# Attention scores computed twice per head, with row maxima carried as operand rows, in a fused vision-text block

### What does this kernel compute?

```python
q, k, v = (qkv[0], qkv[1], qkv[2])
scores = jnp.einsum('bhqd,bhkd->bhqk', q, k) / math.sqrt(Hd)
rel = jnp.abs(pos[None, :] - pos[:, None]).astype(jnp.float32)
bias = -slopes[:, None, None] * rel
probs = jax.nn.softmax(scores + bias[None], axis=-1)
out = jnp.einsum('bhqk,bhkd->bhqd', probs, v)
...
h = h + _L0_attn_ref(_layernorm(h, axis=-1), ...)
h = h + _L0_ffn_ref(_layernorm(h, axis=-1), ...)
```

### What does the change do?

Scores are made twice. In the first pass they are made by queries, as before, and VectorE only takes each row's maximum (with distances added). GpSimd splits four heads' maxima into three bf16 parts, TensorE turns them into rows, and a DMA writes the rows into the query operand. In the second pass the scores are made by keys (108 operand rows: 96 products, 9 for the linear part of the distances, 3 for the maxima); a further matmul with a triangular table corrects the diagonal block, where the sign of the distance changes. ScalarE's exponential then writes from PSUM straight into `probsT`. The transposes of `probs` and both copies out of them are gone. The maximum pass runs four head pairs ahead of the exponential pass. Six of eight PSUM banks form three double slots, shared by both passes in the order of `UNITS`; the general products have two banks in place of three. The schedule of the general products over the steps is new (`GENERAL`), the first layer norm of image n+2 is made in iteration n, and the operand parts are made in two halves and loaded in four groups of heads instead of two.

```diff
+GENERAL = {
+    0: [("y2", "late"), ("pv3", "prev")],
+    1: [("v01", "own"), ("v2", "own"), ("otok3", "prev"), ("mt1", "own")],
+    2: [("xt0", "next"), ("xt1", "next"), ("qk0", "next"), ("ont1", "prev")],
+    3: [("qk1", "next"), ("proj0", "prev"), ("proj1", "prev")],
+    4: [("qk2", "next")],
+    5: [("pv0", "own"), ("mt2", "own")],
+    6: [("x2t0", "prev"), ("x2t1", "prev"), ("otok0", "own"), ("qk3", "next")],
+    7: [("ffn0", "prev"), ("ffn1", "prev")],
+    8: [("ffn2", "prev"), ("ffn3", "prev")],
+    9: [("pv1", "own"), ("mt3", "own")],
+    10: [("otok1", "own"), ("ffn4", "prev")],
+    11: [("ont0", "own"), ("ffn5", "prev")],
+    12: [("ffn6", "prev"), ("ffn7", "prev")],
+    13: [("pv2", "own"), ("mt0", "next")],
+    14: [("otok2", "own"), ("y0", "prev")],
+    15: [("y1", "prev")],
+}
...
+UNITS = [[("max", 0, 0), ("exp", 0, 1), ("max", 1, 2)],
+         [("exp", 1, 0), ("max", 2, 1), ("exp", 2, 2)]]
+LEAD = 4
...
+def max_of(it, p):
+    if p < PAIRS - LEAD:
+        return (it, p + LEAD) if has("own", it) else None
+    return (it + 1, p + LEAD - PAIRS) if has("next", it) else None
+def exp_of(it, p):
+    return (it, p) if has("own", it) else None
...
+        slot = [psum(f"slot{k}", [P, 2, 512]) for k in range(3)]
+        bank = [psum(f"bank{k}", [P, 512]) for k in range(BANKS)]
...
+            def load_max(name, g, it):
+                step_taken(sp, name, it)
+                sp.dma_start(q_aug[KLIN:KMAX, 4 * g:4 * g + 4, :],
+                             max_rows[:, g % 2, :]).then_inc(max_loaded[g], 16)
...
+            def split_maxima(n, g):
+                maxima_done(pool, n, g)
+                k, done = g % 2, n * (4 * GROUPS) + 4 * g
+                parts = max_parts[:, k, :, :, :]
+                pool.tensor_copy(parts[:, :, 0, :], row_max[:, k, :, :]).then_inc(max_step, 1)
+                wait_alone(pool, max_step, done + 1)
+                pool.tensor_tensor(max_rest[:, k, :, :], row_max[:, k, :, :], parts[:, :, 0, :],
+                                   ALU.subtract).then_inc(max_step, 1)
+                wait_alone(pool, max_step, done + 2)
+                pool.tensor_copy(parts[:, :, 1, :], max_rest[:, k, :, :]).then_inc(max_step, 1)
+                wait_alone(pool, max_step, done + 3)
+                pool.tensor_tensor(parts[:, :, 2, :], max_rest[:, k, :, :], parts[:, :, 1, :],
+                                   ALU.subtract).then_inc(max_step, 1)
...
+            def exps(b, p, t, k, second):
+                act.wait_ge(scored[k], slot_uses(b, p, second) + 1)
+                for i in range(2):
+                    h = 2 * p + i
+                    last = act.activation(probsT[0:rows(t), h % RING, t, :], slot[k][0:rows(t), i, 0:S], ACT.Exp,
+                                          scale=slope(h))
+                last.then_inc(emptied[k], 1)
...
-            def exps(b, h):
-                for t in range(NT):
-                    act.wait_ge(scores_taken, b * (NT * H) + NT * h + t + 1)
-                    if t == 0 and not (isinstance(b, int) and b == 0 and h < 2):
-                        two = lagged(b, h, 2)
-                        for u in (1, 2):
-                            k, n = turn(*two, u)
-                            act.wait_ge(turned[k], n)
-                    act.activation(probs[0:rows(t), h % 2, t, :], nscore[0:rows(t), h % 2, t, :], ACT.Exp,
-                                   bias=nmax[0:rows(t), h % 2, t:t + 1], scale=-1.0).then_inc(probs_ready, 1)
...
-            def take_turned(b, h, u):
-                k, n = turn(b, h, u)
-                act.wait_ge(turned[k], n)
-                act.activation(probsT[0:rows(u), h % RING, u, :], turn_ps[k][0:rows(u), 0:S],
-                               ACT.Copy).then_inc(turned_taken[k], 1)
...
-            def bias_and_max(b, h, tiles):
-                for t in tiles:
-                    wait_alone(dve, scores_ready, b * (NT * H) + NT * h + t + 1)
-                    if t == 0 and not (isinstance(b, int) and b == 0 and h < 2):
-                        wait_alone(dve, probs_ready, b * (NT * H) + NT * (h - 1))
-                    dve.tensor_tensor_reduce(nscore[0:rows(t), h % 2, t, :],
-                                             score_ps[t][0:rows(t), 0:S],
-                                             dist[0:rows(t), (2 - t) * P:(2 - t) * P + S],
-                                             -slope(h), 3.0e38, ALU.add, ALU.min,
-                                             nmax[0:rows(t), h % 2, t:t + 1]).then_inc(scores_taken, 1)
+            def maxima(n, p, t, k, second):
+                if p % 2 == 0 and t == 0 and not (isinstance(n, int) and n == 0 and p < 4):
+                    wait_alone(dve, max_step, n * (4 * GROUPS) + (4 * (p // 2) - 4))
+                wait_alone(dve, scored[k], slot_uses_max(n, p, second) + 1)
+                for i in range(2):
+                    at = 2 * (p % 2) + i
+                    last = dve.tensor_tensor_reduce(biased[0:rows(t), t, i, :], slot[k][0:rows(t), i, 0:S],
+                                                    dist[0:rows(t), (2 - t) * P:(2 - t) * P + S], 1.0, -3.0e38, ALU.add,
+                                                    ALU.max, row_max[0:rows(t), (p // 2) % 2, t, at:at + 1])
+                last.then_inc(emptied[k], 1)
...
-            def scores(b, h):
-                for half in range(2):
-                    if h == HALF * half:
-                        pe.wait_ge(aug_loaded[half], b * 192 + 192)
-                for t in range(NT):
-                    n = NT * h + t
-                    if not (isinstance(b, int) and b == 0 and h == 0):
-                        pe.wait_ge(scores_taken, b * (NT * H) + n - 2)
-                    pe.matmul(score_ps[t][0:rows(t), 0:S], q_aug[:, h, t * P:t * P + rows(t)], k_aug[:, h, :],
-                              start=True, stop=True).then_inc(scores_ready, 1)
-            def transpose_probs(b, h, tiles):
-                pe.wait_ge(probs_ready, b * (NT * H) + NT * (h + 1))
-                for u in tiles:
-                    k, n = turn(b, h, u)
-                    if not (isinstance(b, int) and b == 0 and NT * h + u < 2):
-                        pe.wait_ge(turned_taken[k], n - 1)
-                    for t in range(NT):
-                        last = pe.transpose(turn_ps[k][0:rows(u), t * P:t * P + rows(t)],
-                                            probs[0:rows(t), h % 2, t, u * P:u * P + rows(u)],
-                                            ident[0:rows(t), 0:rows(t)])
-                    last.then_inc(turned[k], 1)
...
+            def scores(it, p, second):
+                for what, t, k in UNITS[second]:
+                    got = max_of(it, p) if what == "max" else exp_of(it, p)
+                    if not got:
+                        continue
+                    n, q = got
+                    g, first = q // 2, q % 2 == 0 and t == 0
+                    if first and what == "max":
+                        wait_alone(pe, aug_loaded[g], n * 192 + 192)
+                    if first and what == "exp":
+                        wait_alone(pe, max_loaded[g], n * 16 + 16)
+                    uses = slot_uses(it, p, second)
+                    if not (isinstance(uses, int) and uses == 0):
+                        wait_alone(pe, emptied[k], uses)
+                    here = slice(t * P, t * P + rows(t))
+                    for i in range(2):
+                        h = 2 * q + i
+                        if what == "max":
+                            lhs, rhs = q_aug[0:KPROD, h, here], k_aug[0:KPROD, h, :]
+                        else:
+                            lhs, rhs = k_aug[0:KMAX, h, here], q_aug[0:KMAX, h, :]
+                        last = pe.matmul(slot[k][0:rows(t), i, 0:S], lhs, rhs, start=True, stop=(what == "max"))
+                    for i in range(2 if what == "exp" else 0):
+                        last = pe.matmul(slot[k][0:rows(t), i, here], ident_bf[0:rows(t), 0:rows(t)],
+                                         diagonal[0:rows(t), 0:rows(t)], start=False, stop=True)
+                    last.then_inc(scored[k], 1)
...
+            def maxima_rows(name, n, g, it):
+                wait_alone(pe, max_step, n * (4 * GROUPS) + 4 * (g + 1))
+                def fn(ps):
+                    for t in range(NT):
+                        last = pe.matmul(ps[0:12, t * P:t * P + rows(t)],
+                                         max_parts[0:rows(t), g % 2, t, :, :].rearrange("p c h -> p (c h)"),
+                                         ident_bf[0:rows(t), 0:rows(t)], start=True, stop=True)
+                    return last
+                fill(name, it, fn)
...
```

More of the change, by code:

```diff
@@ L86, in parts_of, with has @@
     return tuple(p for p, on in here if on)
+def has(part, it):
+    return part in parts_of(it)
 def uses_in(k, it, before=None):
@@ L367, in body @@
+            def body(it):
+                nxt = it + 1
+                if has("own", it):
```

(44 more changed lines are left out.)

748 lines of the change are left out of this document (385 added, 363 removed).

### What did one profiled run look like?

The page is one execution under the profiler, slowest core; times in us unless marked ns, Lnnn a source line. Parts: engine busy times, 40 slices in busy tenths (PEclk is TensorE's granted clock), DMA queues, the critical chain, the costliest instruction groups (busy, mean ns, idle before and its releaser), DMA issues.

```text
span 1920.3 us, 54787 instructions
## 1 busy us (share of the span) xinstructions
PE 1810.2 (94%) x15222; PEld 1531.7 (80%) x15222; DVE 1595.7 (83%) x5228; ACT 1486.6 (77%) x3297; POOL 751.6 (39%) x528
## 2 busy tenths in 40 slices
PE   1679999999999999999999999999999999999995
PEld 1458888888888888888888888888888888888875
DVE  4788888888888888888888888888888888888872
ACT  1368888888888888888888888888888888888871
POOL 3223333444433344443334444333444443344312
PEclk9589999999999999999999999999999999999997
DMA  3432223333322333332333333233333323333200
GB/s 95 61 44 59 55 54 67 58 62 63 65 54 53 67 58 62 63 65 55 53 67 58 62 63 64 54 54 67 58 62 63 64 55 54 67 58 63 53 17 15
DMA packets 150221, 112.01 MB, mean 58 GB/s; under 512 B 16468, under 2 KB 145542, under 8 KB 150182
## 3 DMA queue, kind: packets, MB, share of 16 engines
q1 hardware_dynamic: 150182, 111.53, 32.5%
HBM read 22.50 MB, written 10.91 MB: 17 GB/s over the span
## 4 chain that ended last, share of the span: by engine, by line
PE 63%; DVE 15%; issue 11%; ACT 8%; DVEq 1%; POOL 1%; ACTq 1%; SPq 0%; DMA 0%; POOLq 0%
PE bank L948 25%; PE turn_ps L909 18%; PE bank L927 9%; PE score_ps L899 8%; ACT probs L522 5%; DVE nscore L697 4%; DVE xn L716 2%; DVE probsT L751 2%; PE bank L958 2%; ACT probsT L509 2%; DVE stats L705 2%; PE bank L939 2%; ACT x2T_high L504 1%; DVE nmax L697 1%; DVE v_sb L722 1%
## 5 line engine op out<-in xcount | busy, mean ns | idle before, releaser
L697 DVE CUSTOM_DVE_ANT_0 nscore<-score_ps,dist 128x333 f32<-128x333 f32 (+1 forms) x1536 | 724.2, 496 | 66.5 <-PE score_ps L899 62.4
L522 ACT ACTIVATE probs<-nscore,nmax 128x333 f32<-128x333 f32 (+1 forms) x1536 | 763.1, 564 | 18.3 <-DVE nmax L697 18.3
L509 ACT ACTIVATE probsT<-turn_ps 128x333 f32<-128x333 f32 (+1 forms) x1024 | 453.6, 446 | 308.4 <-PE turn_ps L909 300.3
L909 PE MATMUL turn_ps<-ident,probs 128*128 128x128 f32 (+3 forms) x4608 | 671.3, 267 | 12.2 <-ACT probsT L509 8.7
L909 PEld LDWEIGHTS turn_ps<-ident,probs 128*128 128x128 f32 (+3 forms) x4608 | 549.1, 144 | 141.0 <-ACT probs L522 69.7
L899 PE MATMUL score_ps<-k_aug,q_aug 96*128 96x333 bf16 (+1 forms) x1536 | 308.3, 308 | 25.4 <-DMA k_aug<-qk_parts 16.2
L751 DVE COPY probsT<-turn_ps 128x333 f32<-128x333 f32 x512 | 255.5, 499 | 7.9 <-PE turn_ps L909 7.6
L425 POOL TENSOR_SCALAR var_eps<-moments 128x3 f32<-128x3 f32 x64 | 15.4, 240 | 610.3 <-DVE moments L709 610.3
L433 POOL TENSOR_TENSOR act_T_low<-relu_T,act_T_high 128x666 fp32r<-128x666 f32 x128 | 207.3, 1619 | 102.1 <-DVE act_T_high L817 102.1
L927 PE MATMUL bank<-probsT,v_sb 128*32 128x333 f32 (+1 forms) x3072 | 242.2, 447 | 0.0
L948 PE MATMUL bank<-w2T,act_T_high 128*128 128x256 f32 (+1 forms) x768 | 194.5, 292 | 5.6 <-POOL act_T_low L433 5.6
(11 more groups left out here) (114 smaller groups left out, 3084.9 us busy)
## 6 DMA issues: line engine op xcount, KB each, us to landing
q_aug<-qk_parts SPq DMA_DIRECT2D x384, 83.2 KB, 3.5
k_aug<-qk_parts SPq DMA_DIRECT2D x384, 83.2 KB, 4.1
h_old<-h_bias SPq DMA_DIRECT2D x32, 384.0 KB, 2.6
imgA<-x_dram SPq DMA_DIRECT2D x32, 256.0 KB
out_dram<-x SPq DMA_DIRECT2D x32, 256.0 KB
imgB<-x_dram SPq DMA_DIRECT2D x32, 128.0 KB
imgB<-x_dram SPq DMA_DIRECT2D x32, 112.0 KB
h_new<-txt_dram SPq DMA_DIRECT2D x32, 77.0 KB
```

The costliest lines, as they stand in the source:

```text
L509: act.activation(probsT[0:rows(u), h % RING, u, :], turn_ps[k][0:rows(u), 0:S], ACT.Copy).then_inc(turned_taken[k], 1)
L522: act.activation(probs[0:rows(t), h % 2, t, :], nscore[0:rows(t), h % 2, t, :], ACT.Exp, bias=nmax[0:rows(t), h % 2, t:t + 1], scale=-1.0) ...
L697: dve.tensor_tensor_reduce(nscore[0:rows(t), h % 2, t, :], score_ps[t][0:rows(t), 0:S], dist[0:rows(t), (2 - t) * P:(2 - t) * P + S], -slo ...
L909: last = pe.transpose(turn_ps[k][0:rows(u), t * P:t * P + rows(t)], probs[0:rows(t), h % 2, t, u * P:u * P + rows(u)], ident[0:rows(t), 0: ...
```

### How fast was the old version?

| | before |
|---|---|
| time, median of 3 runs (range) | 1919.31 us (1919.09 to 1919.37) |
| profiled execution, its own time (span) | 1920.3 us |
| PE (TensorE matmul) busy | 1810.2 us (94%) |
| DVE (VectorE) busy | 1595.7 us (83%) |
| ACT (ScalarE) busy | 1486.6 us (77%) |
| POOL (GpSimd) busy | 751.6 us (39%) |
| chain that ended last, by engine | PE 63%, DVE 15%, issue 11%, ACT 8% |

### Did it help?

Change in run time: +9.9%.

The changed kernel took 2108.55 us (median of 4 runs, 2108.02 to 2108.99) against 1919.34 us beside it: 1.0985 times as long, 95% interval 1.097 to 1.1001.

The account below looks back on a forecast made before the run. TensorE's stream was taken to set the time: roughly 1,620 us of work, 110 us of earlier idle and 40 us of new stalls gave 1,770 us, 8 in 10 between 1,660 and 1,890 us, chance of faster 0.84.

Parts of the forecast that it names:

- the stalls: TensorE waiting on other engines and banks: one to three us per image, 30 to 100 us in all, 40 us in the sum.
- the token transposes ahead of the first query block: Both stand in one step, so TensorE waits there for ScalarE and VectorE; no separate size, counted in the new stalls.
- the stretch around layer norm: VectorE has maxima, high and middle parts and three 757 ns normalizations in two short steps; no separate stall size.
- two banks in place of three: General results share two PSUM banks instead of three, expected to hand back part of the saving; no separate size.
- Neither binds on average: VectorE loses 255.5 us of copies, ScalarE 453.6 us, so neither was expected to set the time on average.
- the work: On TensorE: net loss of about 190 us, leaving it the longest engine at about 1,620 us of work.
- the removed transposes: On TensorE: the 4608 f32 transposes of the probabilities go, taking out 671.3 us.
- the added score matmuls: On TensorE: 1536 more score matmuls, priced by the existing ones at 308.3 us.
- corrections: On TensorE: 1536 diagonal corrections of at most 128 columns, about 105 ns each or less, some 140 us.
- turned maxima: On TensorE: 384 small matmuls that turn the maxima, some 35 us.
- The rival: TensorE waits 7 us or more per image, eating the whole saving: about 1,960 us; chance of slower 0.14.
- The late loads: Within the slower case: loads of maxima and keys arrive late, with waits of 7 us or more per image.

### Why was the prediction wrong?

**The main cause.** The change made TensorE's work shorter, but left TensorE waiting several times in every image, and at two of these waits its clock mostly fell to half. Its idle time grew from 110.1 to 334.7 us. With the same matmuls ordered so that these waits are nearly gone, the kernel took 1880.8 us instead of 2108.6, and beat the kernel before (1919 us).

**The sum, as the runs give it.** TensorE's busy time at nearly full clock can be read from that last version: 1716.4 us for the same 14,070 matmuls, mean clock 0.978 where the kernel before had 0.981. Against the 1810.2 us of the kernel before, the work is 93.8 us shorter. The changed kernel needed 1772.5 us for it, 56.1 us more, at a mean clock of 0.937. And it was idle 224.6 us longer. Together, -93.8 + 56.1 + 224.6 = 186.9 us, the difference of the two spans (2107.2 and 1920.3). The split between work and clock rests on this comparison of two orders of the same matmuls, and waits too short to show as idle count as work in it; the idle time is read directly.

**The step that failed: the stalls.** The prediction allowed one to three us of new stall per image, 40 us in all, and named right places: the token transposes ahead of the first query block, the stretch around layer norm, two banks in place of three. What failed was the size. Five waits that come back in every image (for the turned maxima, the token transposes, a relu block, the squares and the transposes for the feed-forward part) add up to 237 us, 7.4 us per image. The largest, 79.9 us for the maxima, was not on the list: GpSimd split them only behind two other tasks. The prediction said of VectorE and ScalarE "Neither binds on average", and took that as room for the waits. In streams that run in order, what counts is whether each result is there at the place where it is asked for, and VectorE at 64% and GpSimd at 42% busy were still late at such places.

**A term that was missing: the clock.** The prediction priced idle time at its own length. At the wait for the maxima, mostly 2.65 us, the granted clock fell to 0.50 in 28 of 32 cases, for about 3 us in most images and about 10 us in seven, and while it was low two score matmuls took 0.56 us from start to start instead of 0.29. At the 1.7 us wait for the relu block it fell in 20 of 30. A gap of 2.5 us per image, put into the kernel before by a small transfer and nothing else, cost 128 us by the medians; in the profiled run it was 70 us of idle time and 45 us of longer busy time for the same matmuls. And 11 needless matmuls per image, put into the wait for the maxima, made the changed kernel 39 us faster. The Trainium skill ("TensorE: Matmul & The Clock Gate", section "HAM oscillation — how this bites in real kernels") describes a matmul kernel that waits for a transfer in each pass and starts each next pass on the lower clock. The traces here agree that waits bring the lower clock back in image after image, but they show it at shorter waits, 1.7 to 2.7 us against about 3 to 5 us in that example, and not at every one.

**A term of the wrong size: the work.** The prediction expected 190 us less work on TensorE; it was 93.8. It priced the transposes and the added score matmuls by the busy time of rows of the page, and such a row counts the time in which any of its matmuls ran, overlaps with their neighbours included. Counted from each matmul's start to the next one's, idle time left out, over the whole trace, the removed transposes took 521 us in the kernel before, not 671.3. In the version that took 1880.8 us the added score matmuls, corrections and turned maxima took 226, 99 and 34 us, where the prediction had 308.3, 140 and 35. So the removed side was priced 150 us too high and the added side 124 us, which nearly cancels: some 160 us less work remains for what the prediction listed. Most of the rest is in products that were not meant to get dearer: 1,064 us in the kernel before, 1,126 us in that version. No run shows why.

**The rival.** The prediction's way to the slower side, waits of 7 us or more per image with about 1,960 us, was the right one, and its 7 us per image was the measured growth of idle time (224.6 us in 32 images). It came out 150 us too low since the saving in work was half as large as it had assumed and the clock was left out. The late loads that it named were not the cause in the changed kernel: waits for loads of the key operand are 7.7 us there. The range ended at 1,890 us and held none of this.

**Why single repairs did not restore the speed.** With GpSimd's order changed alone, so that the maxima came in time, the kernel got slower (2172.2 us): the wait moved to the normalized rows, 113.9 us. Most of that is a side effect of the move. GpSimd's long passes now ran while VectorE normalized, and the normalizations took 105.5 us in all instead of 34.4. Another single move, of GpSimd's edge differences, did help, to 2046.2 us. Four waits taken out by order gave 2013.4 us, a plan that gave the layer-norm chain one more step 2278.6 us because the operand loads then came late. Shortening that chain (layer norm right behind the projection, casts on ScalarE) helped only when the tasks that stood ahead of urgent ones on VectorE and GpSimd were moved as well. The last such move, a cast on VectorE ahead of the takes of its step and one turned block of maxima two places earlier, took out a 1.8 us wait per image and the lower clock at it, and took the kernel from 1976.7 to 1880.8 us.

### What carries over to other kernels?

When a change thins out the stream of the engine that was full, sum the waits place by place, not by average load: for each result that the full engine asks for, find what stands ahead of it in the producer's order. On TensorE ask of each gap whether the clock falls at it, and count how often in the whole trace and not in one image; in this case the lower clock came to some 56 us on top of 225 us of idle time. When a task is moved on GpSimd, look at what VectorE does at that moment. A wait that is taken out alone may only uncover the next, so look at the whole chain, and price removed matmuls from start to start in the timeline, not by the busy time of their row.

### What did the runs show of the hardware?

- The length of a gap alone did not settle whether the clock fell. In the changed kernel it fell at 20 of 30 waits for the relu block and at none of 32 waits for `xT_low`, most of both 1.7 us long. In one image a 1.72 us wait for the relu block (ending at 626.03) was followed by 0.66 and 0.50, and a 1.71 us wait for `xT_low` (ending at 654.43) by 1.00:

```profile
626.00:628.00 2.00, 1.97 (x9) 1.49 (x10) 0.17 (x1) 1.69 (x5) 1.80 (x3) 0.66 0.22 66
628.00:630.00 2.00, 2.00 (x10) 1.62 (x9) 1.95 (x7) 1.02 (x3) 1.75 (x3) 0.50 0.22 68
...
654.00:656.00 2.00, 1.57 (x11) 1.53 (x12) 0.28 (x1) 0.38 (x1) 0.00 (x0) 1.00 0.37 114
```

- TensorE's sequencer seems to run well ahead of its matmuls: with a semaphore that it counts up in its own stream, the DMA started so early that hardly any wait was left (10.4 us in all); the wait came (77.8 us) only when the DMA hung on a result that another engine had taken.
- A normalization on VectorE (128x256, f32, SBUF to SBUF) took 0.40 to 0.44 us wherever no pass of GpSimd longer than 0.9 us overlapped it: all 192 in the changed kernel, 132 of 192 in the kernel before. Where one did, it took 1.34 to 1.90 us (the other 60 in the kernel before) and 1.30 to 1.89 us (60 with GpSimd's order changed). So the mean of 757 ns in the kernel before is a mix of the two. The traces show the coincidence; no run varied it alone.
